# Fold of a motif layer: another order of the nine taps, other neighbour buffers, reloads of 16 partitions instead of 32

## The diff under test

The taps are taken in the order 0, 5, 1, 6, 2, 7, 3, 8, 4. Buffer `ha` now serves taps 0 to 4 and `hb` taps 5 to 8, so that the buffers still alternate. Between two taps in a row of the same buffer only one block of 16 partitions changes its motif row, so each reload brings 16 partitions; there are still seven per chunk. The signs of the rounding constant go by the tap and no longer alternate in the new order, so the constant's sum that is left in PSUM is brought in by one set of four matmuls ahead of the first tap and one behind the last, where before there was only the first.

```diff
+ORDER = (0, 5, 1, 6, 2, 7, 3, 8, 4)
...
-    put("selb", (p[:, None] // MG + p[:, None] // 112 == np.arange(9)[None]) * 1.0)
+    put("selb", (p[:, None] // MG + (p[:, None] // MG >= 3) == np.arange(9)[None]) * 1.0)
...
-                def following(n, k):
-                    i = 6 - k
-                    h, loaded = (hb, S[f"hb_loaded{n % 4}"]) if k % 2 else (ha, S[f"ha_loaded{n % 4}"])
-                    pool.wait_ge(S["y_ready"], y_at(n, k))
-                    pool.indirect_dma_start(h[n % 4][16 * i:16 * i + 32, :], None, src,
-                                            bass.IndirectOffsetOnAxis(ap=idxr[:, i, n:n + 1], axis=0)).then_inc(loaded, 16)
+                def following(n, p):
+                    k = ORDER[p]
+                    i = 7 - k
+                    h, loaded = (hb, S[f"hb_loaded{n % 4}"]) if k > 4 else (ha, S[f"ha_loaded{n % 4}"])
+                    pool.wait_ge(S["y_ready"], y_at(n, p))
+                    pool.indirect_dma_start(h[n % 4][16 * i:16 * i + 16, :], None, src,
+                                            bass.IndirectOffsetOnAxis(ap=idxr[:, i + 1, n:n + 1], axis=0)).then_inc(loaded, 16)
...
-                    z = rows((ha, hb)[k % 2][n % 4])[:, 2 - ki + r0:2 - ki + r1, 0:WM]
+                    z = rows((ha, hb)[k // 5][n % 4])[:, 2 - ki + r0:2 - ki + r1, 0:WM]
...
+                def magic_left(n, end):
+                    for q in range(4):
+                        kind = 0 if n == q == 0 else 2 if (n, q) == (NF - 1, 3) else 1
+                        last = mm(bank[4 * (n % 2) + q][:, 0:384], ident_b[:, :], left_b[:, 3 * end + kind, :],
+                                  start=(not end), stop=bool(end), skip_group_check=True)
+                    return last
...
-                        for q in range(4):
-                            kind = 0 if n == q == 0 else 2 if (n, q) == (NF - 1, 3) else 1
-                            mm(bank[b0 + q][:, 0:384], ident_b[:, :], left_b[:, kind, :], start=True, stop=False, skip_group_check=True)
+                        magic_left(n, 0)
...
+                    if p == 8:
+                        last = magic_left(n, 1)
                     last.then_inc(S["summed"], 1)
```

More of the change, by code:

```diff
@@ L42 @@
 HALO = FR + 2
+ORDER = (0, 5, 1, 6, 2, 7, 3, 8, 4)
 def const_layout():
     widths = dict(ident=128, avg=128, ones=128, icol=96, i72=NW,
-                  bmask=NW, self8=8, w8=8, jrow=9, ktab=9, rep=128, sela=9, selb=9, low=2, selk=81, base=NF,
-                  cnt=2 * C, left=6 * C, sel=15 * NW, sele=6 * NW)
+                  bmask=NW, self8=8, w8=8, jrow=9, ktab=9, rep=128, sela=9, selb=9, selk=81, base=NF,
+                  cnt=2 * C, left=12 * C, sel=15 * NW, sele=6 * NW)
     at, out = 0, {}
@@ L99, in const_table @@
     put("sela", (p[:, None] // MG == np.arange(9)[None]) * 1.0)
-    put("selb", (p[:, None] // MG + p[:, None] // 112 == np.arange(9)[None]) * 1.0)
-    put("low", np.stack([p % 32 < MG, p % 32 >= MG], axis=1) * 1.0)
+    put("selb", (p[:, None] // MG + (p[:, None] // MG >= 3) == np.arange(9)[None]) * 1.0)
     i, k, j = p[:, None, None] // MG, np.arange(9)[None, :, None], np.arange(9)[None, None]
@@ L106, in const_table @@
     cols[[0, -1]], cols[[1, -2]] = 1, 2
[L109 to L113, removed]
+    left = np.zeros((2, 3, 2, C))
+    for kind, row, kis in ((0, 0, (0,)), (0, 1, (0, 1)), (1, 0, (0, 1, 2)), (1, 1, (0, 1, 2)), (2, 0, (1, 2)), (2, 1, (2,))):
+        for col in range(C):
+            signs = [1 - 2 * (k % 2) for k in ORDER if k // 3 in kis and 0 <= col - k % 3 < WM]
+            first = [f for f in (0, 1, -1) if max(abs(f + sum(signs[:m])) for m in range(len(signs) + 1)) < 2][0]
+            left[:, kind, row, col] = -first * MAGIC, (first + sum(signs)) * MAGIC
+    put("left", np.broadcast_to(left.reshape(1, -1), (128, 12 * C)))
     rows_ = np.full((64, 2), 3.0)
@@ L165, in motif_kernel @@
         ident_b = sb("ident_b", [128, 128], BF16)
-        left_b = sb("left_b", [128, 3, 2 * C], BF16)
+        left_b = sb("left_b", [128, 6, 2 * C], BF16)
         diag = sb("diag", [128, len(PE_T), 9, 128])
@@ L170, in motif_kernel @@
         idxb = sb("idxb", [128, NF], U32)
-        idxr = sb("idxr", [2 * MG, 7, NF], U32)
+        idxr = sb("idxr", [MG, 9, NF], U32)
         arena = sb("arena", [128, ARENA])
-        left_f = arena[:, 18000:18000 + 6 * C]
+        left_f = arena[:, 18000:18000 + 12 * C]
         bank = [ctx.enter_context(nc.psum_tensor(f"bank{i}", [128, 512], F32)) for i in range(8)]
@@ L267, in motif_kernel @@
         offc = small[0:MG, 608:626]
-        ir = small[0:2 * MG, 640:640 + 7 * NF].rearrange("p (j n) -> p j n", j=7)
+        ir = small[0:MG, 640:640 + 9 * NF].rearrange("p (j n) -> p j n", j=9)
         rep = small[:, 800:818]
@@ L274, in motif_kernel @@
         ia = small[:, 924:924 + NF]
-        tr = small[0:2 * MG, 960:974].rearrange("p (a j) -> p a j", a=2)
         tb_ = small[:, 974:983]
@@ L340, in end_image, with y_at @@
             eng.drain()
-        def y_at(n, k):
-            return 18 * (n // 2) + 2 * k + n % 2 + 1
+        def y_at(n, p):
+            return 18 * (n // 2) + 2 * p + n % 2 + 1
         def pairs(flat, first, n):
@@ L361, in _ @@
             sp.dma_start(cst[:, :], cst_d[:, 0:cnt_at]).then_inc(setup_dma, 16)
-            sp.dma_start(left_f, cst_d[:, left_at:left_at + 6 * C]).then_inc(setup_dma, 16)
+            sp.dma_start(left_f, cst_d[:, left_at:left_at + 12 * C]).then_inc(setup_dma, 16)
             sp.dma_start(w_lo[:, :], qkv_w[0:128, :]).then_inc(setup_dma, 16)
@@ L650, in _ @@
                 for n in range(0, NF, 2):
[L651 to L655, removed]
+                    for p in range(7):
+                        following(n, p)
+                        following(n + 1, p)
+                        if p in (0, 2, 4, 6) and n + 2 < NF:
+                            (first_a, first_a, first_b, first_b)[p // 2](n + 2 + p // 2 % 2)
                 end_phase(pool, FOLD)
@@ L816, in _ @@
                 for n in range(0, NF, 2):
-                    for k in range(9):
+                    for p in range(9):
+                        k = ORDER[p]
                         for c in (n, n + 1):
@@ L820, in _ @@
                             kj = k % 3
-                            at_ = y_at(c, k)
+                            at_ = y_at(c, p)
                             act.wait_ge(S["y_ready"], at_)
@@ L1096, in _ @@
                 link(nc.vector.tensor_copy(idxb[:, :], ib))
[L1098 to L1102, removed]
+                link(nc.vector.tensor_tensor(ir, rep[0:MG, 0:9].rearrange("p (j a) -> p j a", a=1).to_broadcast([MG, 9, NF]),
+                                             c_("base", MG).rearrange("p (a n) -> p a n", a=1).to_broadcast([MG, 9, NF]), ALU.add))
                 nc.vector.tensor_copy(idxr[:, :, :], ir).then_inc(S["idx_ready"], 1)
@@ L1107, in _, with product, above @@
                 end_phase(dve, GRAM)
-                def product(n, k):
-                    at_ = y_at(n, k)
+                def product(n, p):
+                    k = ORDER[p]
                     r0, r1 = fold_rows(n, k // 3)
                     ki, kj = k // 3, k % 3
-                    if k == 0:
+                    if p == 0:
                         dve.wait_ge(S[f"ff_loaded{n % 4}"], 16 * (n // 4 + 1))
-                    if k % 2:
-                        dve.wait_ge(S[f"hb_loaded{n % 4}"], b * (64 * NF // 4) + 64 * (n // 4) + 16 * (k // 2 + 1))
+                    if k > 4:
+                        dve.wait_ge(S[f"hb_loaded{n % 4}"], b * (64 * NF // 4) + 64 * (n // 4) + 16 * (k - 4))
                     else:
-                        dve.wait_ge(S[f"ha_loaded{n % 4}"], b * (80 * NF // 4) + 80 * (n // 4) + 16 * (k // 2 + 1))
+                        dve.wait_ge(S[f"ha_loaded{n % 4}"], b * (80 * NF // 4) + 80 * (n // 4) + 16 * (k + 1))
                     a = rows(ff[n % 4])[:, r0:r1, kj:kj + WM]
-                    z = rows((ha, hb)[k % 2][n % 4])[:, 2 - ki + r0:2 - ki + r1, 0:WM]
+                    z = rows((ha, hb)[k // 5][n % 4])[:, 2 - ki + r0:2 - ki + r1, 0:WM]
                     nc.vector.scalar_tensor_tensor(rows(yy[n % 2])[:, r0:r1, kj:kj + WM], a, ck[:, k:k + 1], z,
                                                    ALU.mult, ALU.mult).then_inc(S["y_ready"], 1)
-                def above(n, k):
-                    at_ = y_at(n, k)
+                def above(n, p):
+                    k = ORDER[p]
+                    at_ = y_at(n, p)
                     r0, r1 = fold_rows(n, k // 3)
@@ L1152, in _ @@
                 for n in range(0, NF, 2):
[L1153 to L1157, removed]
+                    for p in range(9):
+                        product(n, p)
+                        product(n + 1, p)
+                        above(n, p)
+                        if p == 0 and n:
                             finish(n - 2)
-                        above(n + 1, k)
-                        if k == 0 and n:
```

(21 more changed lines are left out.)

## The computation

```python
motif_nn = jnp.take_along_axis(motif, u_max[..., None, None], axis=3)
term = jnp.floor(motif * motif_nn * c_max[..., None, None] / Cg)
out_ser = motif * batch_mask + term
ser2 = out_ser.reshape(B, G, 9 * Cg, L).reshape(B, G, Cg, 9, Hm, Wm)
for k in range(K * K):
    ki, kj = (k // K, k % K)
    out = out.at[:, :, :, ki:ki + Hm, kj:kj + Wm].add(ser2[:, :, :, k])
```

## Where the time went without the edit

| | before |
|---|---|
| time, median of 3 runs (lowest to highest) | 17037.91 us (17033.9 to 17052.85) |
| profiled execution: time, span | 17018.02 us, 17016.3 us |
| TensorE matmul busy | 14400.4 us, 85% |
| VectorE busy | 11031.9 us, 65% |
| ScalarE busy | 5596.6 us, 33% |
| GpSimd busy | 2622.5 us, 15% |
| software DMA queue | 849.43 MB, 18.2% of the 16 engines' span |
| hardware DMA queue | 1192.13 MB, 27.8% |
| chain of waits: share of indirect reloads | 12% |

### Its profile

The page is one execution under the profiler, slowest core; times in us unless marked ns, Lnnn a source line. Parts: engine busy times, 40 slices in busy tenths (PEclk is TensorE's granted clock), DMA queues, the critical chain, the costliest instruction groups (busy, mean ns, idle before and its releaser), DMA issues.

```text
span 17016.3 us, 192403 instructions
## 1 busy us (share of the span) xinstructions
PE 14400.4 (85%) x75496; PEld 9220.7 (54%) x75496; DVE 11031.9 (65%) x18667; ACT 5596.6 (33%) x8880; POOL 2622.5 (15%) x1901
## 2 busy tenths in 40 slices
PE   8878899788997889978889788897888978889788
PEld 3566435664356643566435664356643566445664
DVE  8645876458764587645876458764587745877458
ACT  3323333233332333333333333333333323333333
POOL 0011300113001130011400113001130012300123
PEclk9879998789987899879998789987898878988789
DMA  2256612566125661256622566225662166621665
GB/s 74 71 141 184 152 51 71 144 182 154 50 70 146 180 156 50 68 153 175 154 52 65 159 170 154 53 65 167 165 149 56 62 173 163 147 53 62 177 166 142
DMA packets 1057368, 2054.29 MB, mean 121 GB/s; under 512 B 49186, under 2 KB 796066, under 8 KB 1056420
## 3 DMA queue, kind: packets, MB, share of 16 engines
q1 hardware_dynamic: 891556, 1192.13, 27.8%
q0 software_dynamic: 164864, 849.43, 18.2%
HBM read 1502.39 MB, written 503.32 MB: 118 GB/s over the span
## 4 chain that ended last, share of the span: by engine, by line
PE 60%; DMA 16%; DVE 13%; issue 7%; ACT 1%; POOL 1%; SPq 1%; POOLq 0%; DVEq 0%; ACTq 0%
PE bank L1221 18%; DMA arena<-x_normed,idxr 12%; PE bank L1335 11%; PE bank L1244 7%; PE bank L1285 5%; PE bank L1266 5%; DVE arena L1134 5%; DVE arena L1123 4%; PE bank L1253 4%; DMA arena<-x_normed 2%; PE bank L1315 2%; PE bank L1375 1%; DVE arena L1148 1%; PE bank L1294 1%; PE bank L1297 1%
## 5 line engine op out<-in xcount | busy, mean ns | idle before, releaser
L1375 PE MATMUL bank<-arena,cst 128*128 128x380 f32 x9120 | 3400.9, 519 | 801.1 <-DVE arena L1134 800.9
L930 DVE SCALAR_TENSOR_TENSOR arena<-arena,dwt 128x512 f32<-128x512 f32 x5376 | 3593.8, 746 | 0.0
L1221 PE MATMUL bank<-arena,diag 128*128 128x512 f32 x6912 | 3061.0, 597 | 0.0
L1375 PEld LDWEIGHTS bank<-arena,cst 128*128 128x128 f32 x9120 | 1808.8, 204 | 1978.2 <-DVE arena L1134 920.9
L826 ACT ACTIVATE arena<-arena 128x1520 f32<-128x1520 f32 (+2 forms) x1152 | 1670.7, 1452 | 3454.7 <-DVE arena L1123 3349.1
L1123 DVE SCALAR_TENSOR_TENSOR arena<-arena,small 128x1520 f32<-128x1520 f32 (+2 forms) x1152 | 2009.0, 1775 | 877.3 <-DMA arena<-x_normed,idxr 659.1
L1335 PE MATMUL bank<-arena 126*120 126x216 f32 x9728 | 1923.1, 360 | 622.3 <-ACT arena L801 399.1
L1221 PEld LDWEIGHTS bank<-arena,diag 128*128 128x128 f32 x6912 | 1278.4, 189 | 1776.6 <-issue 1770.1
L1335 PEld LDWEIGHTS bank<-arena 126*120 126x120 f32 x9728 | 1844.7, 191 | 672.3 <-issue 632.4
L640 POOL DMA_INDIRECT arena<-x_normed,idxr x896 | 1583.3, 1767 | 2809.1 <-DVE arena L1123 2700.3
L1134 DVE SCALAR_TENSOR_TENSOR arena<-arena 128x1520 bf16<-128x1520 f32 (+2 forms) x1152 | 1931.9, 1711 | 14.6 <-ACT arena L826 12.2
(11 more groups left out here) (167 smaller groups left out, 11783.2 us busy)
## 6 DMA issues: line engine op xcount, KB each, us to landing
arena<-x_normed SPq DMA_DIRECT2D x384, 756.0 KB
arena<-x_rows SPq DMA_DIRECT2D x160, 768.0 KB, 6.9
v_pieces<-arena SPq DMA_DIRECT2D x128, 768.0 KB, 3.3
arena<-v_pieces SPq DMA_DIRECT2D x192, 512.0 KB, 16.8
arena<-in_x SPq DMA_DIRECT2D x128, 768.0 KB, 5.7
x_rows<-arena SPq DMA_DIRECT2D x128, 768.0 KB, 3.9
x_rows<-arena POOLq DMA_DIRECT2D x32, 3072.0 KB, 14.2
arena<-in_x POOLq DMA_DIRECT2D x32, 3072.0 KB, 14.8
```

Source lines behind the costliest of these rows:

```text
L930: ins = nc.vector.scalar_tensor_tensor(a, tap(t, j), dwt[:, t, j:j + 1], a, ALU.mult, ALU.add)
L1221: last = mm(bank[6 + q % 2][:, :], diag[:, t - 6, j, :], pre[:, t, j // 3:j // 3 + 4, j % 3:j % 3 + 128], start=(j == 0), stop=(j == 8))
L1375: last = mm(dst, wgt, rows(src)[:, a:z, kj:kj + WM], start=False, stop=(k == 8), skip_group_check=True)
```

## Timing with the edit

Change in run time: -1.7%.

| | before | after |
|---|---|---|
| time, median (four executions each) | 17040.7 us | 16746.9 us |
| span of the profiled execution | 17016.3 us | 16752.1 us |
| VectorE idle ahead of the products, in all | 877.3 us | 585.2 us |
| of that, ended by a reload's landing | 659.1 us in 252 waits | 357.2 us in 137 waits |
| of that, ended by a full load of `hb` | 107.7 us | 114.5 us |

The ratio of the times is 0.9828, with a 95% interval of 0.9815 to 0.9841: the change made the kernel 1.7% faster. One of the four executions after took 32837.54 us at a mean granted TensorE clock of 0.424; it is not in the ratio, and without it the median is 16740.0 us. VectorE's idle time ahead of the products fell by 877.3 - 585.2 = 292 us between the two profiled executions, whose spans differ by 264 us; the median times differ by 294 us.

A forecast was written before the change was run, and what follows sets the result against it. VectorE was taken to bound the fold, stopped by late reloads. Removing most of 659.1 us of waits gains about 560 us, the added 105 us of TensorE nearly all hidden: 16,480 us, range 16,300 to 16,860 us.

The forecast's parts named there:

- 560 us of gain: Fold: waits on reloads, 659.1 us before, mostly go, a tenth to a fifth staying; gain about 560 us.
- VectorE paces, TensorE has room: Fold, per pair of chunks: VectorE needs 66.5 us, TensorE 57.6 us, so VectorE sets the pace and reloads stop it.
- Fewer bytes, earlier landing: Software queue, two taps: 1.97 MB before, 1.47 MB after; a reload's landing goes from 13.7 us to about 10 us.
- under the 12 us that are free, so most of the 659.1 us should go: Fold reloads: estimated landing about 10 us, needed some 12 us after issue, so most waits on them vanish.
- a tenth to a fifth left: Fold: share of the 659.1 us of reload waits kept for hardware-load bursts and the start of each fold.
- The bursts: Fold: hardware loads come in bursts that still cause waits, within the tenth to a fifth left, together with fold starts.
- The start of each fold: All buffers fill at once there, so it will still wait, within the tenth to a fifth left.
- The added matmuls: Four more per chunk, 0.82 us; 105 us of TensorE over 128 chunks, nearly all inside 8.9 us slack a pair.
- the strongest rival of the forecast: Fold: latency and full-load bursts keep the waits, added matmuls lie behind the last tap: 17,140 us; chance of slower 0.07.

## Looking back

### Why the prediction was half right: the waits went with the bytes, but only half of them

**The main cause.** VectorE sets the pace of the fold, and it stood still for reloads that landed too late. Halving each reload from 32 to 16 partitions took bytes out of the DMA queues, and VectorE's idle time ahead of the products fell from 877.3 to 585.2 us, 292 us, beside 294 us of the median time (264 us between the two profiled executions). The forecast was 16,480 us, in a range of 16,300 to 16,860 us; the measured 16,746.9 us lie inside it, with about half of the 560 us of gain that were forecast. That it is mainly the bytes was shown by putting 32 partitions back in the otherwise changed kernel: 16962.56 us, 216 us slower than the change, with 561.3 us of waits on reloads instead of 357.2 us. The reloads that are still late meet a full load and the hardware queue's transfers at once; that kept most of the 357.2 us.

**VectorE paces, TensorE has room: right.** The forecast had VectorE as the engine that limits the fold. After the change TensorE is idle for 556.0 us before its taps, 552.5 us of it until VectorE is done, and of VectorE's 585.2 us ahead of the products 357.2 + 114.5 us end with the landing of a DMA into a neighbour buffer.

**Fewer bytes, earlier landing: right in kind.** From a quarter fewer bytes in the software queue the forecast took the median time from a reload's issue to its landing from 13.7 us to an estimate of 10 us; measured was 10.9 us in the same part of the first fold.

**The term that was mis-sized: "under the 12 us that are free, so most of the 659.1 us should go", with a tenth to a fifth left.** The 12 us are the time from a reload's issue to the product that needs it. Measured were 357.2 us left, 54%. The step compared a median landing with the free time, but a wait is made by a late landing, not by a median one: the longest was 21.7 us before and 20.8 us after, and 326 of the 896 reloads still took over 12 us, where 581 had. Most of the waits stand, as before the change, at two of the nine taps of a pair of chunks, the fourth and the eighth: they were 278 and 246 us there and fell to 117 and 195 us. The reloads for these taps are issued behind a full load of 983 KB; so is the reload for the sixth tap, which behind a fold's first pair does not wait. What makes the two late is the full load and the hardware queue's transfers at the same time: in one pair of the first fold the two queues kept the 16 engines 95% and 94% busy ahead of the two waits, and 77% ahead of the sixth tap. With the later hardware loads cut to an eighth, which leaves most of that data out, the wait was 38.5 us and the time 16442.32 us; with the later full loads cut to an eighth instead it was 62.4 us and 16450.58 us. Either figure is near the 16,480 us of the forecast, which had in effect priced the fold without that collision. The bursts were named in the forecast, and given too small a share.

**The order in the queue has a part of its own.** With the same bytes, but full loads issued in halves behind each of eight taps, the wait fell to 240.3 us and the time to 16680.34 us, ratio 0.9795 to before against the change's 0.9828, although the median landing of a reload rose from 10.7 to 11.5 us. At the later of the two taps two thirds of the wait went, from 195 to 64 us over all folds; at the earlier one it rose from 117 to 155 us, and why is not shown.

**The start of each fold: right that it would still wait.** Idle time that ended with the first loads of `hb` or with the start of the phase was 107.7 and 77.8 us before, 114.5 and 77.6 us after; smaller reloads do nothing for these. The waits on reloads in the first pair of chunks of each fold halved, from 82 to 41 us over all folds.

**The added matmuls: off the path, as forecast.** The forecast priced the second set of constant-adding matmuls at 105 us of TensorE, inside its slack. The group's line before, with 512 of them, and after, with 1,024 (busy time and mean ns behind the bar), and the wait that ended with them after the change:

```profile
L1368 PE MATMUL bank<-left_b,ident_b 128*128 128x384 bf16 x512 | 112.4, 346 | 153.6 <-POOLq L331 104.7 <-DVE arena L1148 48.7
L1361 PE MATMUL bank<-left_b,ident_b 128*128 128x384 bf16 x1024 | 206.5, 333 | 114.5 <-POOLq L332 100.8 <-DVE arena L1149 13.7
...
  DVE arena L1149: 12.9, 13
```

The added ones kept TensorE busy for 94 us more, near the 105 us, and VectorE's finish waited for them only 12.9 us in all; before, it had waited 25.2 us for the last tap's matmuls. So the strongest rival of the forecast, waits that all stay and added matmuls on the path for 17,140 us, did not come about; but one of its reasons, the bursts of the full loads, has a part in the half of the waits that was left.

**What stays open.** With reloads of 32 partitions in both, the new order of taps was still about 74 us faster than the kernel before, with 98 us less waiting on reloads (561.3 against 659.1 us). In the new order two reloads in a row go to blocks of partitions that lie apart, where before they had one block of 16 in common; whether that is the reason was not tried.

### What to carry to other kernels

When a wait on a small DMA is to be shortened, look at what lands late, not at the median landing: name the taps at which the waits stand, and read from the timelines what was issued before them on every queue. A load that one engine waits for shares the DMA engines with prefetches from other queues; here halving its own bytes took some 204 us of waits away (561.3 to 357.2 us with the same order of taps), taking either of the two colliding streams out of its way some 300 us more, and spreading one of them evenly 117 us. Cutting a stream down in an experiment shows in one run what the collision costs.

### What the runs showed of the hardware that had not been expected

- A full load of 983 KB took a median of 18.0 us (`ha`) and 12.3 us (`hb`) to land beside the hardware queue's loads, and 6.1 and 6.0 us with the later ones of these cut to an eighth, although the mean DMA share of the stretch was only 0.64 with them. A mean share well under one does not say that a transfer finds the engines free: ahead of the two waits of one pair of chunks the share was 0.95 and 0.94 over 7 us. In "DMA: Bandwidth & Descriptors", section "Bandwidth", the Trainium skill has 6.15 us for 1 MB from DRAM, counted without the issuing engine's part. The 6 us of the run without the collision, counted from issue to landing, are close to that; the 18.0 us with it are three times as much.
- TensorE's granted clock fell after VectorE's stops. In the stretch from 1630 to 1980 us its mean was 0.92 before and 0.94 after, and 1.00, that is 2.4 GHz throughout, in both runs in which VectorE hardly waited. In that pair TensorE stood idle for 4.36 us behind the wait of the fourth tap, and its next eight matmuls took 5.39 us where those behind them took 2.72 us; the mean clock from 1938 to 1945 us, about this point, was 0.77, part at 1.2 and part at 2.4 GHz. Little of it reached VectorE, whose finish waited for TensorE 12.9 us in all.
- The issue of a reload on GpSimd took as long for 16 partitions as for 32: a mean of 1791 ns after and 1767 ns before. Fewer partitions bought transfer time, not issue time.
